# Writing each chunk's embeddings to the scratch with two transfers in place of eight

### Which function is being tuned?

```python
def _cin_forward(inputs, filters):
    x0 = prev = inputs                                 # (B, 32 fields, 32 dims)
    outs = []
    for W in filters:                                  # (1, 32*32, 128), (1, 32*128, 128)
        z = jnp.einsum('bhd,bmd->bhmd', x0, prev)
        b, h, m, d = z.shape
        cur = jax.nn.relu(jnp.einsum('bpd,pn->bnd', z.reshape(b, h * m, d), W[0]))
        prev = cur
        outs.append(cur)
    return jnp.sum(jnp.concatenate(outs, axis=1), axis=-1)

e = jnp.stack([tbl_0[ids[:, 0]], ..., tbl_31[ids[:, 31]]], axis=1)
z = _cin_forward(e, (filter_0, filter_1))
h = jnp.concatenate([z.reshape(z.shape[0], -1), dense_ctx], axis=1)
h = jnp.maximum(h @ W_top1 + b_top1, 0.0)
h = jnp.maximum(h @ W_top2 + b_top2, 0.0)
y = h @ W_top3
```

### Which lines change?

A chunk's 128 by 128 tile of `emb` goes to the scratch in two transfers of 128 rows of 512 bytes, one for each copy, in place of eight of 32 rows. The destination's pattern runs through block, field and column. The same bytes go to the same places, and the wait for them counts to 32 for each chunk and not to 128.

```diff
             def spread(c):
 
                 sp.wait_ge(gathered[c], 16 * GATHERS)
-                for k in range(BLOCKS):
-                    for twice in range(2):
-                        sp.dma_start(scratch[c, twice * F:(twice + 1) * F, k * P:(k + 1) * P],
-                                     emb[k * F:(k + 1) * F, c]).then_inc(scratch_in, 16)
+                for twice in range(2):
+                    sp.dma_start(scratch[c, twice * F:(twice + 1) * F].rearrange("f (k x) -> k f x", k=BLOCKS),
+                                 emb[:, c]).then_inc(scratch_in, 16)
                 if c == 1:
                     load_f1(F1_EARLY)
-                sp.wait_ge(scratch_in, 32 * BLOCKS * c)
+                sp.wait_ge(scratch_in, 32 * c)
```

### What did one profiled run look like?

One profiled execution on the slowest core, in us unless ns is written; L12 is line 12 of the kernel. 1 busy time (PEld: TensorE's weight loads), 2 busy tenths in 40 slices (PEclk: granted clock), 3 DMA queues, 4 the chain that ended last, 5 costly groups with the idle time before them and its releaser, 6 DMA issues.

```text
span 243.3 us, 3891 instructions; the slowest of 8 cores (239.7 to 243.3 us)
## 1 busy us (share of the span) xinstructions
PE 231.6 (95%) x1013; PEld 184.1 (76%) x1013; DVE 212.8 (87%) x589; ACT 200.8 (83%) x682; POOL 155.5 (64%) x118
## 2 busy tenths in 40 slices
PE   7499798989999999999999999999999999999996
PEld 6377567758887888878887888788878888788784
DVE  1559499998999899989999899989998999779981
ACT  4255889788979898899979997999799988988851
POOL 4742637734388928983798557881748156699950
PEclk9979889999999999999999999999999999999999
DMA  4444976895495549875799369635992354870000
GB/s 66 96 117 87 224 214 119 166 282 115 118 239 110 102 100 192 213 147 107 119 254 178 75 135 258 141 77 131 253 201 55 77 86 88 218 185 0 0 3 0
DMA packets 20567, 32.54 MB, mean 134 GB/s; under 512 B 3841, under 2 KB 10498, under 8 KB 20546
## 3 DMA queue, kind: packets, MB, share of 16 engines
q0 software_dynamic: 7856, 15.21, 34.9%
q1 hardware_dynamic: 12546, 16.50, 25.0%
q10 hardware_dynamic: 144, 0.59, 1.0%
HBM read 16.69 MB, written 0.92 MB: 72 GB/s over the span
## 4 chain that ended last, share of the span: by engine, by line
PE 79%; DVE 9%; DMA 4%; POOL 3%; issue 2%; SPq 1%; ACT 1%
PE ring L899 22%; PE ring L900 22%; PE ring L901 22%; DVE acc_dve L693 4%; POOL emb L357 3%; PE acc L873 2%; PE acc L879 2%; PE acc L874 2%; DVE f1l L775 2%; DMA w_raw<-in_w 2%; DMA emb<-in_table,table_row 2%; SPq L315 1%; DVE lo L642 1%; DMA rows_sb<-in_rows 1%; PE ring L1004 1%
## 5 line engine op out<-in xcount | busy, mean ns | idle before, releaser
L693 DVE SCALAR_TENSOR_TENSOR acc_dve<-ring,ecol,acc_dve 128x128 f32<-128x128 f32 x392 | 107.4, 341 | 7.2 <-ACT acc_pool L527 4.5
L899 PE MATMUL ring<-f1l,c0h 128*128 128x512 f32 x256 | 102.7, 401 | 4.6 <-DVE c0l L668 2.8
L527 ACT ACTIVATE scaled_t<-ring,ecol 128x128 f32<-128x128 f32 x318 | 93.1, 422 | 10.7 <-PE ring L901 10.3
L900 PE MATMUL ring<-f1h,c0h 128*128 128x512 f32 x256 | 101.5, 397 | 0.0
L901 PE MATMUL ring<-f1h,c0l 128*128 128x512 f32 x256 | 101.3, 396 | 0.0
L899 PEld LDWEIGHTS ring<-f1l,c0h 128*128 128x128 f32 x256 | 48.4, 189 | 18.9 <-DVE c0l L668 4.1
L901 PEld LDWEIGHTS ring<-f1h,c0l 128*128 128x128 f32 x256 | 48.5, 190 | 11.4
L900 PEld LDWEIGHTS ring<-f1h,c0h 128*128 128x128 f32 x256 | 48.6, 190 | 10.7
L389 POOL DMA_DIRECT2D acc_pool<-scaled_t x30 | 31.4, 1058 | 33.2 <-ACT scaled_t L527 33.0
L357 POOL DMA_INDIRECT emb<-in_table,table_row x32 | 36.2, 1131 | 9.0 <-issue 7.6
L527 ACT ACTIVATE acc_pool<-ring,ecol 128x128 f32<-128x128 f32 x112 | 37.9, 423 | 1.2 <-issue 1.2
(11 more groups left out here) (120 smaller groups left out, 232.8 us busy)
## 6 DMA issues: line engine op xcount, KB each, us to landing
acc_pool<-scaled_t POOLq DMA_DIRECT2D x18, 512.0 KB, 5.0
eshift<-scratch SPq DMA_DIRECT2D x28, 256.0 KB
acc_pool<-scaled_t POOLq DMA_DIRECT2D x12, 256.0 KB, 3.7
e<-scratch SPq DMA_DIRECT2D x42, 64.0 KB
w_raw<-in_w SPq DMA_DIRECT2D x8, 256.0 KB, 7.0
e<-scratch SPq DMA_DIRECT2D x7, 256.0 KB
acc_pool<-w_raw POOLq DMA_DIRECT2D x3, 512.0 KB
scratch<-emb SPq DMA_DIRECT2D x56, 16.0 KB
```

Source lines behind the costliest of these rows:

```text
L527: one = nc.scalar.activation(into, ring[:, bank, x * N:(x + 1) * N], ACT.Copy, scale=ecol[:, c, k * F + h + x:k * F + h + x + 1])
L693: nc.vector.scalar_tensor_tensor(out=acc, in0=t, scalar=e, in1=acc, op0=ALU.mult, op1=ALU.add).then_inc(mac_done, 1)
L899: pe.matmul(o, ch, f1l[:, h:h + HPB], start=True, stop=False)
L900: pe.matmul(o, ch, f1h[:, h:h + HPB], start=False, stop=False)
```

### How fast was the old version?

| | before |
|---|---|
| time, median of 3 runs (lowest to highest) | 245.17 us (245.02 to 245.43) |
| the profiled execution: its time, span of its slowest core (core 0) | 245.06 us, 243.3 us |
| TensorE, VectorE, ScalarE, GpSimd busy, core 0 | 95%, 87%, 83%, 64% |
| SyncE's queue waits for the writes to the scratch (line 328), core 0 | 17.6 us, 7 times, longest 3.8 us |
| ScalarE waits for the fourth filter group (line 574), cores 0, 5, 7 | 1.6, 2.0, 1.7 us |
| the same wait, cores 1, 3, 6 | 0.2, 0.3, 0.2 us |
| spans of cores 0, 5, 7 | 243.3, 242.0, 241.8 us |
| spans of cores 1, 3, 6 | 241.2, 240.8, 239.7 us |
| share of the DMA engines in use, core 0, 16 to 21 us, then 21 to 25 us | 0.09, 0.92 |

### Did it help?

Faster: a run takes 1.2% less time than it did.

| | before | after |
|---|---|---|
| time, median of 4 runs each (lowest to highest) | 245.09 us (243.85 to 245.43) | 241.32 us (240.83 to 243.27) |
| ratio after / before | | 0.988, 95% interval 0.9841 to 0.992 |
| the profiled execution: its time, span of its slowest core | 245.06 us, 243.3 us (core 0) | 241.2 us, 239.4 us (core 7) |
| TensorE, VectorE, ScalarE, GpSimd busy (core 0, core 7) | 95%, 87%, 83%, 64% | 96%, 89%, 84%, 64% |
| hardware queue q1: packets, MB | 12546, 16.50 | 11706, 16.50 |

The account below looks back on a forecast made before the run. The prediction took TensorE to bound the kernel over most of the span, with chunk 1's writes in the chain at one place. Its one term gave 245.17 - 1.57 = 243.6 us, range 242.3 to 245.1.

Parts of the forecast that it names:

- ScalarE's wait of 1.57 us: ScalarE's idle time for the fourth filter group, issued behind chunk 1's eight writes; all 1.57 us was to go.
- everything behind that wait: To about 54 us, VectorE then TensorE are nearly full and should hand the shift on; nothing added to the sum.
- everything in the later chunks: Chunks after chunk 1: SyncE's queue has slack, each spread a whole iteration before its products are needed; no gain.
- the gain in chunk 1's writes: SyncE's queue: six fewer issues of 0.46 us, about 2.7 us, so the fourth filter group is issued near 17.9 us.
- the cores with ScalarE's wait are the slow ones: Core 0 has the wait, core 6 hardly; they end at 243.3 and 239.7 us, so the slowest cores gain.
- no longer writes: Writes to the scratch: bytes and rows stay the same, so they were expected to take no longer.
- the reads back about two microseconds sooner: Reads back from the scratch, the first issued at 21.63 us before, should start about two microseconds earlier.
- two long transfers land later than eight short ones: Slower case: 128-row transfers land much later, VectorE's products wait for reads; near 246.0 us, chance of slower 0.09.
- the writes bunch up with GpSimd's accumulating transfers: Slower case, in every chunk: VectorE's products wait for their reads; near 246.0 us, chance of slower 0.09 in all.

### Why was the prediction right in its direction and short in its size?

The kernel went from 245.09 to 241.32 us. The forecast was 243.6 us, from 242.3 to 245.1, so the measured time lies below its range. The main cause of the gain is the shorter issue of chunk 1's writes, in SyncE's queue: with two transfers for chunk 1 alone the kernel took 242.50 us beside 244.36 us, a ratio of 0.992 (0.9889 to 0.995), of the change's 0.988. The rest is a collision of VectorE with GpSimd that the change moved out of the way: with VectorE's instruction moved ahead of GpSimd's and all writes left at eight, the kernel took 243.23 us beside 244.36 us. The forecast's sum had one term, ScalarE's wait of 1.57 us, and put everything behind that wait and everything in the later chunks at nothing. Those are the two steps that failed.

- **Where the change acts.** The forecast placed the gain in chunk 1's writes, which held back the load of the fourth of the second filter's eight groups, and with it ScalarE. That held. The group is issued 1.30 us after the first write and not 3.64 us, 2.34 us sooner where 2.7 us were forecast, since an issue of 128 rows takes 0.63 us and one of 32 rows 0.46 us. ScalarE's wait of up to 1.97 us is gone from all eight cores. From the first to the second low part of layer 0 (VectorE makes one for each half of chunk 0 and a third for chunk 1) the slowest core took 6.40 us before and 4.71 us after, a gain of 1.69 us against the forecast's 1.57 us.
- **Which cores set the time.** The forecast took it that the cores with ScalarE's wait are the slow ones. In the profiled execution they were, but the argument from spans was loose. Core 6's wait of 0.25 us, which the forecast put beside the others, is for the fifth filter group and not for the fourth. And the spans differed by more than the wait, which should have been a warning: core 0 ended 3.6 us after core 6, for 1.6 us of waiting. Of that, 1.70 us lie between the first and the second low part, 1.34 us between the second and the third, where core 0's clock fell, 0.37 us ahead of the first and 0.19 us behind the third.
- **The stretch behind the wait.** The forecast had it that VectorE and then TensorE "are nearly full and should hand the shift on" up to about 54 us. This is the first step that failed: the stretch behind the wait got shorter by itself, from 27.01 to 23.92 us between the second and the third low part on the slowest cores, and the sum had nothing for it. A part goes with TensorE's clock. TensorE's idle 1.81 us before was followed, 1.5 us later, by about 3 us of matmuls at 1.2 GHz (0.63 us each and not 0.40 us); the granted clock of core 0 was 0.59 from 28 to 32 us, with 13 matmuls done where the kernel after does 19 at 1.00. This was to be seen in the trace before. Core 0 took 27.01 us from the second to the third low part and core 4, which had neither wait nor fall, 25.67 us: 1.34 us. That these are the clock's is argued and not shown by a run of its own, for core 1 took 27.18 us with a granted clock of 1.00.
- **The later chunks.** That "the later chunks give nothing" is the second step that failed, by what the later writes set off and not by their own time. VectorE's last subtraction of the second filter took 2.82 to 2.88 us on every core before, behind an addition of GpSimd of 2.40 us, and 0.68 us on seven of eight cores after. With that subtraction placed one bank earlier in the kernel before, and nothing else changed, the kernel took 243.23 us beside 244.36 us, and core 0 took 25.26 us from the second to the third low part against 27.01 us, 1.75 us less. With chunk 1's two transfers alone, the subtraction was long on seven cores. With those two transfers and the subtraction placed earlier, it took 241.41 us beside 244.26 us, ratio 0.9866 (0.9804 to 0.9928): the whole gain, with the writes of chunks 2 to 7 left as they were. That interval overlaps the one of chunk 1 alone; what tells the two kernels apart is that stretch, 25.7 us on seven cores of the one and 23.9 us on all eight of the other. No run shows that the later chunks' writes bring time of their own; that chunk 2's are issued sooner moves GpSimd's addition.
- **How they move it.** After the change chunk 2's reads back are issued 11.9 to 14.2 us after the second low part, against 14.3 to 16.0 us with two transfers for chunk 1 alone. On five cores GpSimd's addition then waits for an accumulating transfer, and VectorE is past its subtraction. That the reads slow that transfer is argued from the rows, and the cores of the change fit it in the main: the wait is 2.11 us where the reads start after 11.9 us, 1.45 us at 12.8, 0.93 us at 13.1, 0.56 us at 13.2 and 0.78 us at 13.9, and there is none on core 5, where they start last (14.2 us) and the collision stays. Core 6's addition also came late, by 2.55 us with the reads at 12.3 us, but its row puts that down to ScalarE. In the kernel before that transfer had landed at most 5.9 to 6.3 us after its issue began; on those five cores it took 6.6 to 7.9 us. It wasn't tried by itself. It is also a near tie: on core 0 after, the two instructions begin 0.04 us apart and no wait delayed the addition. With chunks 2 to 7 alone at two transfers three of the four cores that escaped did so by 0.03 to 0.04 us. So this part of the gain is luck: nothing in the change aims at it.
- **The lock.** Before, VectorE's subtraction took 2.17 us more than alone and GpSimd's addition its usual 2.40 us. On core 0 after, VectorE kept its 0.68 us and the addition took 2.98 us. One of them ran at its own speed and the other was held. The Trainium skill has a rule for this in "SBUF — State Buffer", section "SBUF: two separate sides": the port pair that VectorE and GpSimd share is "an exclusive lock, not a bandwidth split"; a VectorE instruction with two SBUF inputs takes it against a GpSimd instruction that reads SBUF, and whichever starts first has it for the whole instruction. The rows agree on both sides: 2.85 us for VectorE when GpSimd began 0.1 us ahead, and 2.76 and 2.54 us for GpSimd when VectorE had begun 0.20 and 0.43 us ahead (cores 1 and 2 after). Only the near ties differ: with GpSimd's row 0.01 to 0.04 us ahead it was still GpSimd that was held, on six cores.
- **What was given back.** 1.69 + 3.09 us less 0.09 us are 4.69 us, but the slowest core's span fell by 3.9 us. From the third low part to the end it took 190.28 us after and 189.49 us before. From 34 us on the chain of waits now holds TensorE alone up to 60 us, so that low part is no longer what TensorE waits for, and time saved ahead of it is only partly handed on. Of the collision's 1.75 us about 1.3 us reach the end. Counted from the second low part to the end of the span, the seven cores with the collision in the kernel with chunk 1 alone take 214.9 to 215.1 us, and all eight with the subtraction earlier as well take 213.7 to 214.2 us. By whole times, chunk 1's two transfers alone gained 1.86 us, not far from the forecast's 1.57 us, the earlier subtraction alone 1.13 us, and both together 2.85 us.
- **The way it could have been slower.** The forecast expected no longer writes and the reads back about two microseconds sooner, and named as a danger that two long transfers land later than eight short ones. They do, after their last issue: the first read back was issued 2.1 us after the end of that issue (17.43 to 19.52 us), and 1.1 us after it in the kernel before. So it began 1.33 us sooner, counted from the first write, and not two. The other danger was that the writes bunch up with GpSimd's accumulating transfers. One of these did get slower, but that helped.

What stays open: with chunks 2 to 7 alone at two transfers, VectorE of the slowest core idled 1.44 us for a bank at full granted clock, and on core 1 of the kernel before 1.42 us. No row explains it. It has the size of the wait for a bank behind a fall of the clock that the rows do show (1.38 us on core 0 with the subtraction earlier). Whether the clock is behind it too, and behind all of the 1.34 us, isn't settled. And the ratio of the kernel with chunks 2 to 7 alone, 0.9982 (0.9955 to 1.0009), leaves the later writes' share by themselves unsettled.

### What carries over to other kernels?

An idle time on the matrix engine can have a second bill behind it: look at the granted clock in the next few microseconds and at the matmuls done there before adding up a shift. Look for instructions whose longest duration is several times the median of the same shape, since a small change of timing elsewhere can remove or create such a collision. Placing one of the two instructions elsewhere in its program removed it on all eight cores here, where the change by itself left it to chance. And a queue that issues everything pays for each issue in what stands behind it: here moving one load ahead made the next one late on four cores, while fewer issues helped both.

### What did the runs show of the hardware?

- Issuing a transfer of 32 rows of 512 bytes took SyncE's queue 0.46 us, and one of 128 rows 0.63 us in chunk 1 and 0.58 to 0.63 us in chunk 2 (1.17 to 1.25 us for two): four times the rows for about a third more time.
- A 0.68 us subtraction of VectorE, of two SBUF tiles, became 2.85 us when it began 0.1 us after GpSimd's 2.40 us addition; when it began first, or within 0.04 us of the addition, it took 0.68 us and the addition up to 2.99 us. VectorE's scalings of PSUM banks beside that same addition kept their pace, about 0.26 us each.
- Behind a wait of ScalarE of 1.57 us, TensorE idled 1.81 us and then ran about 3 us of matmuls at 1.2 GHz. From the first low part to its end that core took 222.90 us, and a core of the same kernel with neither the wait nor the fall 219.77 us: 3.1 us for a wait of 1.57 us.
